# The halo's V projected token-major, without DMA transposes

**Profiler page.** How to read it: one execution, slowest core, us unless ns; L and a number is a source line. 1 busy time by engine, 2 the same in 40 slices (tenths; PEclk the granted TensorE clock), 3 DMA queues, 4 the chain that set the end, 5 groups by cost and what they waited for, 6 DMA issues and landing times.

```text
span 2177.8 us, 31124 instructions; the slowest of 8 cores (2142.5 to 2177.8 us)
## 1 busy us (share of the span) xinstructions
PE 2062.2 (95%) x10688; PEld 1004.8 (46%) x10688; DVE 997.6 (46%) x2418; ACT 587.2 (27%) x1000; POOL 117.8 (5%) x177
## 2 busy tenths in 40 slices
PE   6999969999999999999998589999999999999997
PEld 2444424555555555555454344444444444444443
DVE  0040017778787878787788543122224231212224
ACT  0040025555555555555555320000000000000002
POOL 3000000000000000000000001000000000000000
PEclk9999989999999999999999899999999999999999
DMA  9994986888888878877797989455539843333307
GB/s 152 169 170 79 176 93 106 142 132 131 137 143 145 128 133 139 146 140 133 123 145 127 138 121 171 69 97 97 97 78 169 143 81 78 78 78 78 77 13 297
DMA packets 407450, 269.29 MB, mean 124 GB/s; under 512 B 358272, under 2 KB 366592, under 8 KB 405248
## 3 DMA queue, kind: packets, MB, share of 16 engines
q0 software_dynamic: 49744, 162.11, 43.4%
q1 hardware_dynamic: 357552, 105.20, 28.0%
HBM read 324.24 MB, written 16.78 MB: 157 GB/s over the span
## 4 chain that ended last, share of the span: by engine, by line
PE 69%; DMA 13%; DVE 8%; issue 5%; SPq 3%; ACT 2%; DVEq 0%; POOL 0%; ACTq 0%; POOLq 0%
PE PS L483 20%; PE PS L430 18%; PE PS L347 14%; DMA R<-R 10%; PE PS L330 5%; PE PS L404 4%; PE PS L279 4%; DVE PS L620 3%; SPq L862 2%; DMA R<-wquad 2%; DVE PS L617 1%; PE PS L381 1%; ACT R L552 1%; DVE R L635 1%; PE PS L382 1%
## 5 line engine op out<-in xcount | busy, mean ns | idle before, releaser
L347 PE MATMUL PS<-XB,R 128*128 128x512 bf16 x2816 | 667.8, 380 | 18.3 <-ACT R L523 18.3
L483 PE MATMUL PS<-R,KV 128*128 128x512 bf16 x2048 | 459.7, 379 | 1.5 <-DVE XB L694 1.5
L347 PEld LDWEIGHTS PS<-XB,R 128*128 128x128 bf16 x2816 | 266.2, 98 | 273.2 <-issue 22.3
L552 ACT ACTIVATE R<-PS,nmax 128x1152 bf16<-128x1152 f32 x256 | 312.3, 1220 | 245.2 <-DVE rcp L633 202.5
L430 PE MATMUL PS<-R,KV 128*128 128x512 bf16 x1624 | 351.2, 379 | 0.0
L483 PEld LDWEIGHTS PS<-R,KV 128*128 128x128 bf16 x2048 | 200.4, 98 | 243.1 <-issue 2.0
L430 PEld LDWEIGHTS PS<-R,KV 128*128 128x128 bf16 x1624 | 158.9, 98 | 191.2
L625 DVE TENSOR_SCALAR_CACHE_REDUCE PS<-PS,nmid 128x256 f32<-128x256 f32 (+6 forms) x224 | 199.9, 893 | 43.4 <-DVE PS L620 43.4
L404 PE MATMUL PS<-R,KV 128*128 128x256 bf16 x1152 | 148.7, 275 | 52.2 <-DMA R<-R 43.3
L725 DVE TENSOR_TENSOR XB<-PS,XB 128x512 bf16<-128x512 f32 x64 | 44.1, 690 | 291.0 <-PE PS L465 291.0
L620 DVE TENSOR_SCALAR_CACHE_REDUCE PS<-PS,c_halo 128x896 f32<-128x896 f32 (+6 forms) x224 | 167.9, 750 | 0.0
(11 more groups left out here) (77 smaller groups left out, 1366.9 us busy)
## 6 DMA issues: line engine op xcount, KB each, us to landing
R<-wsl POOLq DMA_DIRECT2D x44, 1024.0 KB, 9.1
R<-w_r POOLq DMA_DIRECT2D x32, 1024.0 KB, 12.6
R<-wo_r POOLq DMA_DIRECT2D x28, 1024.0 KB, 15.0
R<-wquad POOLq DMA_DIRECT2D x16, 1024.0 KB, 31.7
y<-R SPq DMA_DIRECT2D x16, 1024.0 KB, 5.0
XB<-xt POOLq DMA_DIRECT2D x16, 512.0 KB, 41.2
XB<-xt POOLq DMA_DIRECT2D x4, 2048.0 KB, 24.2
XB<-xo POOLq DMA_DIRECT2D x8, 1024.0 KB, 24.1
```

Of the source, the lines that this page charges most:

```text
L347: mm = t.matmul(bank(6 + n % 2), slot_w(i, kc), XB[:, kc * 1024 + half * 512:kc * 1024 + half * 512 + 512], start=(kc == 0), stop=(kc == D ...
L483: mm = t.matmul(bank(m % 6), zst, wchunk(ob + 8, kc), start=(kc == 0), stop=False)
L552: a.activation(pbuf(u), PS[:, sbuf0(u):sbuf0(u) + KW], AF.Exp, bias=nmax[:, u % 2:u % 2 + 1], scale=-1.0, accum_out=sums[:, u % 2:u % 2 + ...
```

**Timings so far.**

| | before |
|---|---|
| median of 3 runs | 2194.19 us (2191.11 to 2197.46) |
| the profiled execution: time, span of its slowest core (5) | 2179.57 us, 2177.8 us |
| spans of cores 0, 4, 6 | 2142.5, 2157.7, 2172.6 us |
| TensorE (PE) busy, core 5 | 2062.2 us (95%) |
| VectorE (DVE), ScalarE (ACT) busy | 997.6 us, 587.2 us |
| TensorE waits for evictions ahead of the first filler, core 5 | 18.3 us, once |
| TensorE waits for softmax transposes, core 5 | 43.3 us in 24 waits |

**Computes.**

```python
q = rope((x @ wq).reshape(B, S, 32, 128))
k = rope((x @ wk).reshape(B, S, 8, 128))
v = (x @ wv).reshape(B, S, 8, 128)
scores = q @ k.T * 128 ** -0.5          # per head; 4 q heads share a k and v head
scores = where((j <= i) & (j > i - 1024), scores, neg)
x = layernorm(x + (softmax(scores) @ v) @ wo)
x = layernorm(x + x @ W.T + b + lora(x))   # rank 8, 16, 32 or 64 by a gate, top 1
```

**Change tried.** The jobs of quads 2 and 3 are cut otherwise: a job is now 128 tokens of four V heads. 128 tokens of x are the stationary operand and the 512 columns of the weights the moving one, so that the bank holds V token-major. ScalarE evicts it with one instruction to its four places in KV, and the sixteen halo transposes and the waits for them are gone. The own V of the fifth quad (jobs 34 and 35) is evicted to an area of its own in KV in place of the raw buffers.

```diff
+VQUADS = (2, 3)
...
-        def vstage(n):
-            i = n - VHALO[0]
-            a = (i // 2 + 1) * SLOT + 1024 + (i % 2) * 512
-            return KV[:, a:a + 512]
+        def vdst(n):
+            g = (n // 8 - 2) * 4 + 1
+            slots = KV[:, :].rearrange("p (s c) -> p s c", c=SLOT)
+            a = 2048 + (n % 8) * 128
+            return slots[:, g:g + 4, a:a + 128]
...
         def vsrc(n):
-            return vstage(n) if n in VHALO else raw(n)
+            if n < NQUADJ:
+                a = 7 * SLOT + 3072 + (n % 2) * 512
+                return KV[:, a:a + 512]
+            return raw(n)
...
-                        sl, half = divmod(b, 2)
-                        for kc in range(c * w, (c + 1) * w):
-                            mm = t.matmul(bank(b), wblk(blk, kc, sl * 128, 128),
-                                          XB[:, kc * 1024 + half * 512:kc * 1024 + half * 512 + 512],
-                                          start=(kc == 0), stop=(kc == DC - 1))
+                        if q in VQUADS:
+                            for kc in range(c * w, (c + 1) * w):
+                                mm = t.matmul(bank(b), XB[:, kc * 1024 + b * 128:kc * 1024 + b * 128 + 128],
+                                              wblk(blk, kc, 0, 512), start=(kc == 0), stop=(kc == DC - 1))
+                        else:
+                            mm = quad_mms(blk, b, c * w, (c + 1) * w, 0, DC - 1)
...
-                    if s == 0:
-                        t.wait_ge(s_vh, 16 * len(VHALO))
...
                 if n in VHALO:
-                    a.activation(vstage(n), bank(bk), AF.Copy).then_inc(s_ev, 1)
+                    a.activation(vdst(n), bank(bk).rearrange("p (g d) -> p g d", d=128),
+                                 AF.Copy).then_inc(s_ev, 1)
+                    return
+                if kind == "v" and n < NQUADJ:
+                    a.activation(vsrc(n), bank(bk), AF.Copy).then_inc(s_ev, 1)
                     return
                 if n >= 2:
-                    if KINDS[n - 2] == "v" and n - 2 >= 32:
+                    if KINDS[n - 2] == "v" and n - 2 >= NQUADJ:
                         a.wait_ge(s_vt[n % 2], 16 * VT_AT[n % 2][n - 2])
                     else:
                         a.wait_ge(s_rope, ROPE_AT[n - 2])
...
-            v.wait_ge(s_vh, 16 * len(VHALO))
...
             for n in range(NQUADJ):
-                if KINDS[n] == "v":
+                if KINDS[n] == "v" and n not in VHALO:
                     v_transpose(n)
```

More of the change, by code:

```diff
@@ L251, in build_program @@
         s_hp, s_hs, s_ha = sem("half_sum_done"), sem("half_sum_spilled"), sem("half_sum_added")
-        s_vh = sem("v_halo_transposed")
         s_w = [[sem(f"w_in{b}_{c}") for c in range(4)] for b in range(2)]
@@ L862, in v_transpose @@
                 s.dma_start_transpose(out=vtile(g, own * 8 + half * 4, 4).rearrange("p (t d) -> p t d", d=128),
-                                      in_=vsrc(n)).then_inc(s_vh if n in VHALO else s_vt[n % 2], 16)
+                                      in_=vsrc(n)).then_inc(s_vt[n % 2], 16)
             for n in range(NQUADJ):
-                if KINDS[n] == "v":
+                if KINDS[n] == "v" and n not in VHALO:
                     v_transpose(n)
```

**Estimate beforehand.** TensorE was taken to set the stage's time: 17.4 us of gap plus 2.1 us of clock made 19.5 us on core 5, leaving it at 2158, with core 4's 2157.7 us as limit; forecast 2174 us, range 2162 to 2184.

**After the run.** New time over old: 0.9891, so faster.

The changed kernel takes 2166.95 us, the median of four runs (2164.78 to 2170.09). The ratio to the kernel before is 0.9891, with a 95% interval of 0.9858 to 0.9924: about 24 us less of 2194 us, between 17 and 31; the medians lie 27.2 us apart. Ratios here leave out disturbed runs, some of which took over 2400 us. The profiled execution is one of the four, with 2168.09 us; that of before had 2179.57 us, which is less than any of its timed runs.

A forecast was written before the change was run, and what follows sets the result against it.

The forecast's parts named there:

- the chain: Behind core 5's gap: halo V transposes until 298.0, VectorE's rope 304.88, ScalarE's own V eviction 306.26, own V transposes, q evictions, slices.
- 118.21 us: Core 5, before the filler: time the sixteen halo V transposes were said to occupy their queue, until 298.0 us.
- The gap on core 5: TensorE's standstill from 301.6 to 319.94 us ahead of the filler; first slice to start near 302.5, 17.4 us gained.
- The filler's first 32 matmuls: After core 5's gap: 9.03 us instead of 6.9 because the granted clock was 0.78; 2.1 us more gained.
- Core 5 was to end at 2158 us: End of core 5 after the summed gain of 19.5 us from gap and clock.
- core 4's 2157.7 us: Slowest core without a long gap; its time was said to forbid a gain of much more than 20 us.
- 19.5 us: Summed gain on core 5: 17.4 us from the gap ahead of the filler and 2.1 us from the clock.
- The rival: Gap only hid a later wait, for slice weights or softmax transposes: all given back, 2193 us; same 0.06, slower 0.02.
- the four-place evictions: ScalarE's spread-out evictions of V: no cost put on them, since ScalarE is mostly idle there.

The follow-up runs named there:

- the repetition: The changed kernel run once more, unaltered, beside the kernel before on the same chip as three other kernels: ratio 0.9906 (0.9871 to 0.9941), median 2172.85 us.

**Why the prediction was right.**

Main cause of the gain: in the kernel before, the sixteen DMA transposes of the halo's V landed late, because the first weight slices of the filler were fetched on the same DMA engines at the same time, and the change takes away these transposes and the wait for them. VectorE's first own rope waited for the last of them, ScalarE's evictions waited for the ropes, and TensorE stood still ahead of the filler (the gap) for 18 to 25 us on three of eight cores in the profiled execution. The slowest core sets the time. With the slices held back until the transposes had landed, the last landing came at 272 to 276 us on all cores in place of 285 to 315 us, and the kernel before took 0.9882 of its time; without the transposes, as changed, 0.9891. With the transposes left as late as they were (last landing after 305 us on five cores, on three before) and the wait moved away, with the own V in an area of its own as in the change, the gap was 0.7 us on every core and the ratio 0.9931. Whether the small rest of the gain belongs to the transfers themselves stays open.

- The forecast was 2174 us, from 2162 to 2184, with 0.92 for faster; 2166.95 us was measured. The direction, the place and the chain were right.
- One row was misread on the way: its 118.21 us were taken for the time in which the sixteen transposes occupy their queue. They run from the first start to the last end. The first eight took 13.25 us, then the queue was empty for 42 us until the next evictions, and the last eight took 62.97 us. The forecast rests on the end at 298.0 us alone and did not suffer, but the slowed stretch, the one that the slices share, was hidden in it.
- The gap on core 5 was to end near 302.5 us, 17.4 us earlier. It ended at 301.71 us, 18.2 us earlier, of which 0.6 us are an earlier start of the quads.
- The filler's first 32 matmuls were to fall from 9.03 to 6.9 us at the full clock. They took 7.07 us.
- Core 5 was to end at 2158 us and ended at 2159.3. The step that failed is the next one: that this, with core 4's 2157.7 us, bounds the slowest core. After the change core 3 ended at 2166.4 us, 12.7 us later than before, of which 8.6 us are waits for softmax transposes that vary from core to core. So the slowest core of the profiled execution fell by 11.4 us and not by 19.5. Spans of single cores in one execution are no bound on the slowest core of another.
- The size was also taken from one execution, and a mild one; that 19.5 us came near the measured 24 us (17 to 31), and 20.6 us in the repetition, is in part luck. The profiled execution of before, with a gap of at most 24.6 us, was 11.5 us faster than the fastest of its timed runs. With nothing changed but the place of the own V, which leaves the halo transposes alone, gaps of 22.6 to 36.6 us were seen. In the 25 later runs of the kernel before that enter the ratios of four of the experiments, a core took 2171.0 us on the mean, against 2159.3 us in the profiled execution. The slowest core of a run took 2193.9 us there on the mean and 2170.7 us in the changed kernel beside them, the fastest 2148.6 and 2146.6 us: the change takes its time from the slow cores. That longer gaps, or gaps on more cores, are what these had lost is argued, since the timed runs have no trace.
- The rival, a later wait behind the gap that takes everything back, is there but small: from 302 to 420 us TensorE waited for softmax transposes 3.1 us on the mean of the cores before and 5.7 us after, and over the whole execution 29.8 and 33.8 us.
- No cost was put on the four-place evictions, rightly: 0.60 us either way. The own V's area in the change is worth 1 to 3 us of gap where the queue is empty (without it 1.5 to 3.8 us, with it 0.7), too little to show in the time.

The Trainium skill, "TensorE: Matmul & The Clock Gate", section "What's actually happening", says that the engine has two clocks, 1.2 and 2.4 GHz, and falls to the lower one when idle. The trace agrees: on core 5 before the change the granted clock was 0.50, the lower level, from 310 to 315 us in the gap and 0.78 on the mean of the stretch behind it, where the 32 matmuls took 9.03 us; without the gap it stayed at 1.00 and they took 7.07.

The Trainium skill, "DMA: Bandwidth & Descriptors", section "Queues, rings and completion order", says that each DMA engine takes turns between the queues that have work for it. The runs fit: on core 5 the transposes' queue ended at 298.0 us beside the slice loads and at 272.3 us with these held back, and a slice issued at 274.67 us landed 21.1 us later beside the transposes, 11.8 us after its issue in the changed kernel without them.

**What to carry to other kernels.**

A transfer that many engines wait for should not share its last stretch with loads that are needed later: one wait ahead of the later loads gave as much here (0.9882), at one line, as a rewritten projection (0.9891), although gaps of 2.8 to 6.6 us were left ahead of the filler. Look at the wait on every core before its price is taken from one: a gap of 2 us on five cores and of 18 to 25 us on three is one mechanism, and the time is that of the worst. Where a buffer's reuse forces a wait on late transfers, another place for the buffer takes the wait away even if the transfers stay late.

**What was not expected of the hardware.**

The transposes of one form and size had landing times far apart. For the sixteen halo V transposes of the kernel before on core 5, the view of that line from 170 to 300 us gives:

```profile
L862 SPq DMA_TRANSPOSE KV<-KV x16: 1173/1252/15015, 179.8 to 286.8; - x16
...
DMA to landing us min/median/max: 2.4/10.1/40.6
```

The queue's instruction took from 1.2 to 15 us (in ns above), and the data landed between 2.4 and 40.6 us after its issue. Three cores of the kernel before, and four where only the place of the own V was changed, fell on the late side, and the others ended in time; with the slices held back all eight ended in time (last landing by 276.4 us). What puts a core on one side or the other while the slices run beside them was not found.

The drop of the clock does not follow from the length of the gap alone: in the changed kernel with the own V back in the raw buffers, 2.67 us of gap on one core left the first 32 matmuls at 7.07 us, and behind 2.59 us on another 31 of them took 8.75 us.
